# Issuing the output stores of an early-fusion mixture-of-experts layer from ScalarE's queue in place of SyncE's

## The diff under test

The function `store_out`, with its wait for `sum_ok`, moves from SyncE's program to ScalarE's, at the end of the same slots, and the last waits for the landed stores move with it. Nothing else differs.

```diff
@@ in the program of SyncE
-            def store_out(n):
-                b = n % NG
-                sp.wait_ge(W.sum_ok, n + 1)
-                if is_text(n):
-                    sp.dma_start(out[item(n), T_IMG:T, :].rearrange("(p j) d -> p j d", j=W4),
-                                 gat[b][:, 0:W4 * D].rearrange("p (j d) -> p j d", j=W4)).then_inc(gat_out[b], 16)
-                    return
-                for j in range(width(n)):
-                    g, nx = divmod(item(n) * W4 + j, NY)
-                    dst = out[g * GB:(g + 1) * GB, 0:T_IMG, :].rearrange("b (y q) d -> q y b d", q=NY)[nx]
-                    sp.dma_start(dst, gat[b][0:PI, j * D:(j + 1) * D]).then_inc(gat_out[b], 16)
...
-                    for n in stores(i, s):
-                        store_out(n)
...
-            for m in range(CHUNKS - NG, CHUNKS):
-                sp.wait_ge(gat_out[m % NG], out_before(m))
@@ in the program of ScalarE
+            def store_out(n):
+                b = n % NG
+                act.wait_ge(W.sum_ok, n + 1)
+                if is_text(n):
+                    act.dma_start(out[item(n), T_IMG:T, :].rearrange("(p j) d -> p j d", j=W4),
+                                 gat[b][:, 0:W4 * D].rearrange("p (j d) -> p j d", j=W4)).then_inc(gat_out[b], 16)
+                    return
+                for j in range(width(n)):
+                    g, nx = divmod(item(n) * W4 + j, NY)
+                    dst = out[g * GB:(g + 1) * GB, 0:T_IMG, :].rearrange("b (y q) d -> q y b d", q=NY)[nx]
+                    act.dma_start(dst, gat[b][0:PI, j * D:(j + 1) * D]).then_inc(gat_out[b], 16)
...
                     if due("z_norm", i, s):
                         z_norm(chunk_of("z_norm", i))
+                    for n in stores(i, s):
+                        store_out(n)
+            for m in range(CHUNKS - NG, CHUNKS):
+                act.wait_ge(gat_out[m % NG], out_before(m))
```

## The program it belongs to

```python
h = tok_ref(x, gamma, beta, W, b)                 # (16, 169, 128)
h = jnp.concatenate([h, txt], axis=1)             # (16, 681, 128)
h = h + attn_ref(layernorm(h), log_decay, mix_w, mix_b)   # p_t * cumsum(p_s * x), then mix_w
# the feed-forward part, on layernorm(h):
topw, topi = jax.lax.top_k(xf @ Wg, 2)
comb = zeros((N, 8)).at[arange(N)[:, None], topi].add(softmax(topw))
g, u = jnp.split(einsum("nd,edh->enh", xf, Wgu) + bgu[:, None, :], 2, axis=-1)
eo = einsum("enh,ehd->end", silu(g) * u, Wd) + bd[:, None, :]
out = h + einsum("end,ne->nd", eo, comb)
```

## Baseline

| | |
|---|---|
| median of three runs | 768.61 us |
| profiled execution | 769.7 us, span 767.9 us |
| TensorE, weight loads | 564.4 us (73%), 498.0 us (65%) |
| VectorE | 458.2 us (60%) |
| GpSimd | 447.7 us (58%) |
| ScalarE | 239.1 us (31%) |
| SyncE's transfer queue q1 | 109.39 MB, 47.1% of the 16 DMA engines' span |
| ScalarE's transfer queue q10 | 0.41 MB, 0.4% |

### Its profile

How to read it: one execution, slowest core, us unless ns; L and a number is a source line. 1 busy time by engine, 2 the same in 40 slices (tenths; PEclk the granted TensorE clock), 3 DMA queues, 4 the chain that set the end, 5 groups by cost and what they waited for, 6 DMA issues and landing times. The chain is left out here.

```text
span 767.9 us, 12206 instructions
## 1 busy us (share of the span) xinstructions
PE 564.4 (73%) x3221; PEld 498.0 (65%) x3221; DVE 458.2 (60%) x1815; ACT 239.1 (31%) x599; POOL 447.7 (58%) x481
## 2 busy tenths in 40 slices
PE   3693358773887797799898989889997888988200
PEld 2692357762775676678787877778886777877100
DVE  4667587557455667746776666736655563555322
ACT  3511231302334333334343441424433233333000
POOL 6512266626466564356766674436777773777574
PEclk9796556666789888779999896979999999999755
DMA  7298000021656464267777665469887888998322
GB/s 148 58 332 200 18 24 24 23 73 35 212 163 195 121 185 135 87 222 216 209 231 214 183 202 178 145 203 273 262 250 225 266 249 258 285 305 279 96 79 61
DMA packets 85130, 132.93 MB, mean 173 GB/s; under 512 B 14818, under 2 KB 58330, under 8 KB 85062
## 3 DMA queue, kind: packets, MB, share of 16 engines
q1 hardware_dynamic: 73062, 109.39, 47.1%
q0 software_dynamic: 11520, 22.35, 10.2%
q10 hardware_dynamic: 480, 0.41, 0.4%
HBM read 92.01 MB, written 43.75 MB: 177 GB/s over the span
## 5 line engine op out<-in xcount | busy, mean ns | idle before, releaser
L1053 POOL DMA_INDIRECT xbuf<-x,pos x180 | 184.3, 1024 | 127.2 <-DVE pos L1373 71.1
L618 PE MATMUL gu<-space,wts 128*128 128x256 f32 x912 | 245.5, 410 | 1.2 <-DVE space L1487 1.2
L1487 DVE SCALAR_TENSOR_TENSOR space<-gu,wts,space 128x256 f32<-128x256 f32 x228 | 108.8, 481 | 182.5 <-ACT space L946 88.3
L1067 POOL DMA_INDIRECT gat<-ybuf,ypos x180 | 175.0, 972 | 71.9 <-issue 59.6
L946 ACT ACTIVATE space<-gu,wts 128x256 f32<-128x256 f32 x228 | 107.4, 472 | 308.6 <-PE gu L618 297.7
L618 PEld LDWEIGHTS gu<-space,wts 128*128 128x128 f32 x912 | 176.7, 208 | 22.4 <-DVE space L1487 1.6
L618 PEld LDWEIGHTS dn<-wts,space 128*128 128x128 f32 x912 | 125.3, 202 | 31.6 <-DVE space L1487 25.7
L618 PE MATMUL dn<-wts,space 128*128 128x128 f32 x912 | 129.5, 288 | 18.3 <-DVE space L1487 17.7
L790 PE MATMUL xTp<-cst,space 128*128 128x128 f32 x228 | 49.8, 304 | 25.9 <-DMA space<-xbuf 23.9
L1001 POOL TENSOR_TENSOR rs<-ve,nhalf 128x4 f32<-128x4 f32 (+2 forms) x39 | 40.7, 1044 | 31.8 <-DVE ve L1288 30.9
L790 PEld LDWEIGHTS xTp<-cst,space 128*128 128x128 f32 x228 | 29.7, 155 | 34.5 <-DMA space<-xbuf 28.8
(11 more groups left out here) (189 smaller groups left out, 677.7 us busy)
## 6 DMA issues: line engine op xcount, KB each, us to landing
wts<-wall SPq DMA_DIRECT2D x114, 450.0 KB, 4.7
space<-xbuf SPq DMA_DIRECT2D x114, 128.0 KB, 4.3
ybuf<-space SPq DMA_DIRECT2D x114, 128.0 KB
xt<-in_txt_dram SPq DMA_DIRECT2D x16, 256.0 KB, 4.1
xbuf<-zero_rows SPq DMA_DIRECT2D x4, 1024.0 KB, 11.2
xbuf<-zero_rows SPq DMA_DIRECT2D x32, 128.0 KB
out_dram<-gat SPq DMA_DIRECT2D x16, 256.0 KB
xbuf<-x,pos POOLq DMA_INDIRECT x180
```

Of the source, the lines that this page charges most:

```text
L618: return nc.tensor.matmul(o, l, r, start=a, stop=z_)
L1053: nc.gpsimd.indirect_dma_start(out=xbuf, out_offset=bass.IndirectOffsetOnAxis(pos[0:p, c:c + 1], 0), in_=x2[n % NX2][0:p, m // 2 * D:(m // ...
L1067: nc.gpsimd.indirect_dma_start(out=gat[b][0:p, (k * W4 + j) * D:(k * W4 + j + 1) * D], out_offset=None, in_=ybuf[g], in_offset=bass.Indire ...
L1487: V.scalar_tensor_tensor(hid[q % 4], gu_ps[q % 3][:, SLOT:2 * SLOT], wts[k % NW][:, W_B + HT + t:W_B + HT + t + 1], sil[q % 3], ALU.add, A ...
```

## Expected

No engine was taken as full in the tile loop, with late SyncE loads leaving TensorE waiting. At most 6.75 us, less 1.7 and 0.8 us merely moved, left about 4.2: 768.6 - 4.2 = 764.4 us, range 757 to 771 us.

## Measured

Change in run time: +1.0%.

The change makes the kernel slower: 773.71 us (median of 20 runs, 768.61 to 782.82) against 765.6 us for the kernel before, measured again beside it (20 runs, 761.29 to 772.9). The ratio is 1.0104, 95% interval 1.0083 to 1.0126, so 6.4 to 9.6 us are lost. The prediction was 764.4 us with a range of 757 to 771 us; it forecast a gain of 4.2 us, counted from the 768.6 us of three earlier runs.

A forecast was written before the change was run, and what follows sets the result against it.

The forecast's parts named there:

- What bounds the tile loop: Tile loop, about 380 to 715 us: no engine is full; a tile load SyncE issues late leaves TensorE waiting.
- so they cost nothing there: Stores near 588 and 604 us: ScalarE sat idle 7.45 and 6.03 us, longer than 3.55 us of issuing; cost 0.
- The way to the other side: Seven image chunks: next silu held up to 3.4 us each; half reaching TensorE loses 12 us, about 776 us; slower 0.18.
- The gain of 4.2 us: Tile loop: 6.75 us at most from stores delaying TensorE, less 1.7 near 631 us and 0.8 of text stores, merely moved.
- The 0.8 us that the prediction put for text stores: Text stores of the later tiles: about 0.8 us of issuing on the path, counted as merely moved to ScalarE.

## Afterwards

### Why the prediction was wrong

**The main cause of the loss.** ScalarE, in order like every engine, issues four stores of 0.83 us for an image chunk (3.4 to 4.1 us) and holds back the silu, or the copy `x2T`, that VectorE and TensorE need next. The kernel went from 765.6 to 773.71 us. With the image stores alone on ScalarE it took 774.14 us against 764.14; with the text stores alone no change was measured (ratio 1.0031, 0.9989 to 1.0074); with the stores left on SyncE and ScalarE waiting for `sum_ok` and then kept busy by copies for about as long it took 778.49 us against 764.14. With only the first group's stores put back on SyncE the loss was gone (763.26 us against 765.43), so it lies with the first three image chunks. There the lag of a tile's work in the changed kernel (its start less that of the same work in the trace of before) grows by 4.4, 3.1 and 3.4 us.

**What bounds the tile loop: right in general, wrong at these places.** The prediction said that no engine is full there and that a load issued late by SyncE leaves TensorE waiting. At the first image chunk SyncE's 3.6 us of issuing put off two loads, and TensorE waited 0.39 us for one and not at all for the other; with the change the first went out ahead of the store and bought next to nothing. The time that SyncE no longer spent on stores went into its waits for VectorE ahead of the weights' loads, which grew from 214.7 to 251.7 us.

**The step that failed: "so they cost nothing there".** ScalarE's idle time before the next silu was read at two of the seven image chunks (7.45 and 6.03 us, near 588 and 604 us), and the price at the other chunks was set to nothing from them. For those two it held well enough in the outcome: with the later stores on ScalarE and only the first group's on SyncE no loss was measured (ratio 0.9985, 0.9939 to 1.0031). At the first three chunks it failed. At the first one the product that the next silu needs was ready when the issuing began, and the silu came 4.7 us late (at 387.7 in place of about 383.0 us): 0.5 us of waiting and 4.06 us of issuing, the rest the start behind it. Idle time before a silu is not free by its length alone: the issuing begins only when `sum_ok` has come, so it is the part behind that which counts. Near 588 us VectorE's `combine` ended at 586.20 us, and 4.3 of the 7.45 us up to the silu at 590.50 us were left for 3.58 us of issuing; at the first chunk none was left. The term was 0, and it measured 9.5 to 10.0 us for three chunks: so much did the lag grow over them in the traces of the change, of the image stores alone, and of the copies in place of the stores.

**The way to the other side was named, and was the outcome.** The prediction told that ScalarE issuing four stores would hold back the next silu by up to 3.4 us for each of seven chunks and priced it at 12 us, half of it reaching TensorE, for 776 us. Measured was 773.71 us, 8.1 us lost where this rival had 7.8 net of the gain. That it came so close is luck in part, as the split was other: nearly all of the hold at three chunks, nearly none that lasted at four. It also put the wait for `sum_ok` beside the issuing; with the stores left on SyncE and ScalarE only waiting for `sum_ok`, the ratio was 1.0025 (0.9989 to 1.0061).

**The gain of 4.2 us**, which the prediction added up from stores near 588 and 604 us, could be neither shown nor excluded by the times. The run with the later stores on ScalarE and the first group's on SyncE has a ratio of 0.9985 with an interval from 0.9939 (4.7 us) to 1.0031; with one transfer for each image chunk, all from ScalarE, 0.9947 (0.9899 to 0.9994), 4 us, is of the size forecast, but there the issuing itself has shrunk from 26 transfers to 8. The traces speak for a gain, but at another place. From 582 to 720 us of the trace of before, the start of GpSimd's gathers came 5.3, 4.3 and 4.9 us nearer to those of before in the three traces with all later stores on ScalarE (the change, the first group's stores put back, one transfer for each chunk). With all stores on SyncE they came 0.8 us nearer (ScalarE kept busy) and fell 1.3 us further off (ScalarE only waiting). Past the stores near 588 and 604 us, up to 614 us, the gathers of those three traces moved by at most 0.5 us. This is one trace of each, and 9.8 us lost less 5.3 won would be 4.5, below the 6.4 to 9.6 us measured; so the sizes are rough and the gain is not shown. The 0.8 us that the prediction put for text stores is 1.0 us (0.59 and 0.43) on the chain of waits of before; it changed nothing, as it was counted as merely moved.

**The Trainium skill**, page "DMA: Bandwidth & Descriptors", section "Issuing engines are not separate DMA queues", says that starting transfers from several engines saves only the sequencer's time for starting them, since they share the same 16 DMA engines. The runs agree: no change was measured with the text stores, three quarters of the stored bytes, on the other queue (1.0031, interval around 1), and copies on ScalarE without any transfer made the loss. The same section calls that time usually small beside the transfer; here what counted was that 0.83 us, four times in a row, fell on an engine that others wait for, and that made 1%.

**What in the traced pair isn't the change's.** At 255 us, more than 100 us ahead of the first store, the traced execution of after lost 3.8 us: from 248.9 to 265.9 us TensorE's granted clock was 0.50 (1.2 GHz, the lower of its two levels) all the time, against a mean of 0.81 before (249.0 to 266.0 us), and the same eight matmuls took longer. Before, then after:

```profile
255.32 1.10 PE L618 MATMUL dn<-wts,space 128*128 128x128 f32 x8
```

```profile
255.63 1.91 PE L602 MATMUL dn<-wts,space 128*128 128x128 f32 x8
```

No store had been issued yet in either, and with the image stores alone on ScalarE the lag of GpSimd's gathers was 0.1 us just ahead of the first store's delay, so this lag is no effect of the stores. From 476 to 582 us of the trace of before it goes the other way: the trace of after wins back 4.7 us. The granted clock was 0.80 before (505.6 to 520.5 us) and 0.94 after (516.9 to 529.8 us) for the same work. With the image stores alone moved, of which none falls in this stretch, 4.7 us came back as well, so no store issued in this stretch made it. That is how a lag of 13.4 us behind the third store ends as 3.5 us of span.

### What to carry to other kernels

Before an issue is moved to another engine, look at that engine at every place where it will issue, not at two: what does it do in the microseconds behind the point where its wait ends, and who waits for it. In this kernel an issue on SyncE cost only where a load came late by it; on a computing engine it is work in that engine's order, so count the issues (0.83 us each here) and first make them fewer: one transfer of 2 KB rows took as long to issue as one of 512 byte rows.

### What the hardware showed that was not expected

- The time to issue did not follow the bytes: 104 rows of 512 bytes took 0.834 us, 104 rows of up to 2 KB 0.836 us, and a text chunk of 256 KB from 128 partitions 0.338 us, all from ScalarE.
- A text store took 0.424 us to issue from SyncE and 0.338 us from ScalarE.
- A stall is paid more than once: behind the first store TensorE was busy for 1.52 of 5.30 us (383.5 to 388.8 us), then the granted clock was 0.50 from 388.9 to 392.2 us (1.2 GHz, the lower of its two levels), and its next eight `gu` matmuls took 2.72 us in place of 1.89. Before the change the same work ran at 1.00.
